# Decoder layer on eight cores: the last head group in two halves of queries, the groups' statistics in two pairs, and the Wo products between their steps

## The chip, the cores and the metric

One Trainium2 chip, all 8 NeuronCores, each running the same program on its own data (a batch element and one half of its tokens). No core talks to another. The metric is the device time of the slowest core in microseconds, one launch.

## What is computed

A decoder layer on x of 4 batches x 256 tokens x 256 features, in fp32: differential attention, a gated layer routed by token id over a context, and a mixture of experts. The change lies in the attention and in what follows it at once:

```
# 16 query heads, 4 key/value heads (REP = 4), two score sets per head
a1, a2 = softmax(causal(q1 k1^T / 4)), softmax(causal(q2 k2^T / 4))
out  = (a1 - lam * a2) @ v                      # 256 tokens x 16 heads x 32
mean, var over the 256 tokens and the 32 features of each head
out  = ((out - mean) * rsqrt(var + 1e-5) * gn_w + gn_b) * 0.8
x    = x + out @ Wo
# then: layernorm, 4 token-routed gated products, residual,
# layernorm, router with top 2 of 8 experts plus a shared expert, residual
```

## The kernel before

The order of the work is written out by hand, engine by engine. Each engine runs its own list strictly in order; semaphores (`a_sum`, `a_pv`, `a_inv`, `g_agg`, ...) tie the lists together. SP's queue holds the loads of weights, all issued at the start, and the store of the result.

**Attention.** The 16 heads are taken in NG = 4 groups of four, g = 0 to 3, one per key/value head. A group passes through these steps. TensorE makes scores of 128 queries at a time (`scores`, L1173); VectorE takes row maxima from them (`maxima`, six reductions a group, L827); GpSimd writes the negated maxima into the stacked queries (`shift`, L420 and L422); TensorE transposes the stack (`shifted`, L1146), ScalarE copies it out; TensorE makes the transposed scores (`scores_t`, L1186 for the mask in the last group, L1188), ScalarE takes the exponentials (L581); GpSimd clears what lies above the diagonal in groups 0 to 2 (L448). TensorE then makes the softmax sums with a matrix of ones (`summed`, L1217 for keys 0 to 127 and all 256 queries, L1220 for keys 128 to 255 and the second half of the queries, into SUM_BANK) and the weighted values (`valued`, L1197 and L1200, into O_BANK). VectorE inverts the sums (`invert`: transpose L833, reciprocal L835, transpose L837), multiplies the values with them (`normalise`, L846) and adds the two score sets (`add_halves`, L851, for groups 2 and 3; GpSimd's `attended` for 0 and 1). In the loops the score products of group g + 1 are mixed with the sums and values of group g - 1, so a pass g of VectorE's loop (from L909 on) holds the maxima of g + 1, then `later_low` (L780), then `invert(g - 1)` and `normalise(g - 1)`, then the rest of the maxima. Scores rotate through three banks: TensorE may write the next only when `maxima` has read the one three before it (`a_max`).

**Group norm.** For each group VectorE takes statistics over the 256 tokens (`group_stats` L860, `group_aggr` L865 into gmv). Two products with small matrices average them over each head's 32 partitions: `group_mean` (L1243, L1245) and, after VectorE has squared the deviations (`group_means`, L872 for one column, L874 and L876 for several), `group_var` (L1250). `group_vars` (L880, L882) reads the result, GpSimd raises it to the power -0.5 (L487, one instruction for all columns of the set), `centred` (L886) subtracts the mean, and y is made by ScalarE for groups 0 to 2 (L642) and by VectorE for group 3 (L966). HALVES cuts the groups into a set of three (0 to 2) and a set of one (3). `own_tokens` on GpSimd (L433, L436) picks this core's half of the tokens in groups 0 to 2; for group 3 ScalarE (L635) and VectorE (L958) do it.

**Wo.** Eight matmuls (L1332, two for each group, as every fp32 product here shows as two) add y @ Wo on top of x_own (L1326) in WO_BANK; xc (L974) reads it and opens the next layer. `warm` (L1097) are filler matmuls with no use but to keep TensorE going. `row_sums` (L855) on VectorE sums x_own's rows and Wo's rows for the next layer norm's mean; they stand in pass g = 3 of the loop.

`low(i)` on GpSimd (L307) makes the low parts of the expert weights; seven of them are spread over the attention. What follows xc (token-routed layer, experts) is not touched.

Of the kernel before, what the change touches and what calls it, by code (L numbers as in the profile page):

```python
# [27 lines left out]
P = 128  # L28
# [4 lines left out]
VW = 2 * DH  # L33
# [32 lines left out]
def build(nc, a, out):  # L66
    ctx = ExitStack()
    with ctx:
# [42 lines left out]
        y = sb("y", [P, NG, P])  # L111
        gstat, gmv = sb("gstat", [P, NG, 6]), sb("gmv", [P, NG, 2])
# [35 lines left out]
        with ExitStack() as attention:  # L148
            def sb_a(name, shape, dt=F32):
                return attention.enter_context(nc.sbuf_tensor(name, shape, dt))  # L150


            sums_t, inv_t = sb_a("sums_t", [P, 2 * T]), sb_a("inv_t", [P, 2 * T])
# [64 lines left out]
        inv = bank[:, SUM_BANK, 0:2 * NU]  # L218
        MEAN_BANK, FIRST_BANK, PAIR_BANK, KT_BANK = 4, (5, 2), (None, 6, 7), (1, 2)
# [90 lines left out]
        HALVES = (slice(0, NG - 1), slice(NG - 1, NG))  # L310
# [3 lines left out]
        def summed_halves(g):  # L314

            return (a_ao, g + 1) if g < ON_POOL else (a_ao_last, g - ON_POOL + 1)
# [25 lines left out]
        def _(pool):  # L342
# [98 lines left out]

            def past(g, i):
# [17 lines left out]
            for g in range(NG):  # L460
# [12 lines left out]
                if g + 1 < NG:  # L473
                    shift(g + 1, 1)
                    past(g, 2)
                if g > 0:
                    own_tokens(g - 1)
                if g > 1:
                    low(g + 1)
# [5 lines left out]
            for k, gs in enumerate(HALVES):  # L485
                pool.wait_ge(g_eps, k + 1)
                pool.tensor_tensor(gtmp[:, 3, gs], gtmp[:, 2, gs], minus_half.to_broadcast([P, gs.stop - gs.start]),  # L487
                                   ALU.pow).then_inc(g_var, 1)
# [29 lines left out]
        def _(act):  # L518
# [115 lines left out]
            act.wait_ge(a_ao_last, NG - ON_POOL)  # L634
# [4 lines left out]
            for g in range(NG - 1):  # L639
                act.wait_ge(g_var, 1)  # L640
# [73 lines left out]
        def _(dve):  # L714
# [137 lines left out]

            def row_sums(loaded, rows, at, n, first=0):
# [13 lines left out]
            def group_means(k, gs):  # L867
# [46 lines left out]
            for g in range(NG):  # L914
# [21 lines left out]
                if g > 0:  # L936
# [156 lines left out]
        def _(pe):  # L1093
# [186 lines left out]
            for g in range(NG - 1):  # L1280
# [21 lines left out]
                if g + 2 < NG:  # L1302
                    for t in range(NT):
                        queries(g + 2, t)
            shifted(NG - 1, 0)
# [3 lines left out]
            shifted(NG - 1, 1)  # L1309
            summed(NG - 2, 1)  # L1310
# [12 lines left out]
            warm(WARM_BANK, 7)  # L1323
            group_mean(1, HALVES[1])
            pe.wait_ge(w_mean, 1)
            pe.matmul(bank[:, WO_BANK, 0:D + 1], ident[:, :], x_own[:, :], start=True, stop=False, skip_group_check=True)  # L1326
            warm(WARM_BANK, 1)
            group_var(1, HALVES[1])
            pe.wait_ge(w_mean, 2)
            for g in range(NG):  # L1330
                pe.wait_ge(*(g_y, g + 1) if g < NG - 1 else (g_y_last, 1))
                last = pe.matmul(bank[:, WO_BANK, 0:D + 1], y[:, g, :], wo[:, g, :], start=False, stop=g == NG - 1,  # L1332
                                 skip_group_check=True)
            last.then_inc(g_wo, 1)
# [214 lines left out]
```

## Time and profile before

| | us |
|---|---|
| median of 3 runs | 97.55 |
| lowest, highest of them | 95.18, 97.72 |
| the profiled execution's own time | 95.14 |
| its span, slowest core | 93.4 |
| spans of the 8 cores | 92.4 to 93.4 |
| mean granted TensorE clock, every core | 1.000 |
| busy in the span: TensorE, VectorE | 85.0, 68.3 |
| busy in the span: GpSimd, ScalarE | 59.7, 48.3 |

The span goes from the first to the last instruction of the core; the execution's own time has 1.7 us around it. Busy time is the union of an engine's instructions. Times in rows are microseconds from the span's start; all rows are of the slowest core, core 1.

### The profile page before, as it was taken

Reading aid. Unit: us, or ns where it says so; the run is one execution under the profiler, and the core shown is the slowest. Engines: PE = TensorE matmul, PEld = TensorE weight load, DVE = VectorE, ACT = ScalarE, POOL = GpSimd, SP = SyncE. Lnnn points to the kernel's source line nnn. Section 1 sums busy time; section 2 is a strip of 40 time slices with the busy share of each in tenths; the row PEclk is TensorE's granted clock in tenths of the full one; section 3 lists DMA queues with packets and bytes.
Section 4 is the critical chain, followed back from the end, with each engine's and each line's share of the span. In section 5 each row is a group of like instructions: output and inputs, shape, how many; then the busy total and the mean of one; then the engine's idle time right before and its main releaser. Section 6 shows DMA issues by size and latency. Waiting matters only on the chain.

```text
span 93.4 us, 1753 instructions; the slowest of 8 cores (92.4 to 93.4 us)
## 1 busy us (share of the span) xinstructions
PE 85.0 (91%) x606; PEld 61.1 (65%) x606; DVE 68.3 (73%) x175; ACT 48.3 (52%) x99; POOL 59.7 (64%) x97
## 2 busy tenths in 40 slices
PE   3998799699779999999999999989899999999970
PEld 1447588477439558945464456759685869999950
DVE  5935886999998589969976999697634586856510
ACT  0503388024996989593766905442591753563300
POOL 5990695403999998799596564559993799700000
DMA  1979999999995000000000000000000000000001
GB/s 25 280 223 287 332 317 307 311 359 317 326 324 171 0 0 0 0 7 4 0 7 0 0 0 0 0 0 7 0 0 0 0 0 4 0 7 0 0 0 56
DMA packets 5393, 8.58 MB, mean 92 GB/s; under 512 B 548, under 2 KB 4229, under 8 KB 5384
## 3 DMA queue, kind: packets, MB, share of 16 engines
q1 hardware_dynamic: 4808, 8.06, 27.4%
q10 hardware_dynamic: 576, 0.41, 1.6%
q8 instruction: 5, 0.08, 0.4%
q14 instruction: 4, 0.03, 0.1%
HBM read 8.33 MB, written 0.13 MB: 91 GB/s over the span
## 4 chain that ended last, share of the span: by engine, by line
PE 78%; DVE 10%; ACT 6%; issue 2%; POOL 1%; DVEq 0%
PE bank L1146 8%; PE bank L1097 7%; PE bank L1188 6%; PE bank L1390 6%; PE bank L1391 5%; PE bank L1173 4%; PE bank L1217 4%; PE bank L1342 4%; PE bank L1351 4%; PE bank L1119 3%; PE bank L1170 3%; PE bank L1197 3%; PE bank L1396 3%; PE bank L1332 2%; PE bank L1220 2%; PE bank L1110 2%
## 5 line engine op out<-in xcount | busy, mean ns | idle before, releaser
L827 DVE TENSOR_REDUCE nmax<-bank 128x2 f32<-128x512 f32 (+1 forms) x24 | 15.3, 681 | 1.5 <-PE bank L1173 1.5
L581 ACT ACTIVATE probs<-bank 128x512 f32<-128x512 f32 x24 | 13.0, 595 | 6.2 <-PE bank L1188 6.2
L307 POOL TENSOR_TENSOR gu_lo<-gu,gu_hi 128x704 fp32r<-128x704 f32 x8 | 13.3, 1684 | 0.5 <-DVE y L966 0.5
L1173 PE MATMUL bank<-kt,qt 128*128 128x256 f32 (+1 forms) x32 | 11.6, 426 | 0.0
L1188 PE MATMUL bank<-qt,kt 128*128 128x512 f32 x24 | 10.1, 459 | 1.0 <-ACT probs L581 0.5
L1097 PE MATMUL bank<-filler 128*128 128x512 bf16 x26 | 8.6, 456 | 1.5 <-DVE filler L731 1.5
L1146 PEld LDWEIGHTS bank<-ident_r,stack_q 128*128 128x128 f32 x64 | 8.5, 190 | 1.8 <-issue 0.6
L1146 PE MATMUL bank<-ident_r,stack_q 128*128 128x128 f32 x64 | 9.1, 275 | 0.3 <-DVE stack_q L780 0.2
L1170 PE MATMUL bank<-mask,ident_b 128*128 128x256 bf16 (+1 forms) x24 | 7.6, 317 | 0.7 <-DVE qt L816 0.7
L448 POOL TENSOR_SCALAR_AFFINE_SELECT probs<-probs 128x512 f32<-128x512 f32 x12 | 7.4, 640 | 0.0
L685 ACT ACTIVATE gate_t<-bank,half_b 128x176 f32<-128x176 f32 (+1 forms) x9 | 3.8, 426 | 6.0 <-PE bank L1396 5.8
L1119 PE MATMUL bank<-w_pairs,xt 128*128 128x256 f32 x24 | 6.3, 390 | 0.6 <-DVE xt L750 0.6
L420 POOL TENSOR_SCALAR stack_q<-nmax 128x8 fp32r<-128x8 f32 x8 | 1.9, 242 | 7.5 <-DVE nmax L827 7.5
L307 POOL TENSOR_TENSOR dn_lo<-dn,dn_hi 128x1024 fp32r<-128x1024 f32 (+1 forms) x3 | 6.5, 2197 | 0.0
L1173 PEld LDWEIGHTS bank<-kt,qt 128*128 128x128 f32 x32 | 6.3, 197 | 0.3
L587 ACT ACTIVATE gu_hi<-gu 128x704 fp32r<-128x704 f32 x8 | 6.2, 790 | 0.0
L1188 PEld LDWEIGHTS bank<-qt,kt 128*128 128x128 f32 x24 | 4.4, 191 | 2.6 <-ACT probs L581 0.8
L570 ACT ACTIVATE qt<-bank 128x512 fp32r<-128x512 f32 x8 | 4.9, 606 | 1.6 <-PE bank L1146 1.6
L1097 PEld LDWEIGHTS bank<-filler 128*128 128x128 bf16 x26 | 2.8, 117 | 4.4 <-issue 2.0
L1390 PE MATMUL bank<-gu_hi,xnt 128*128 128x352 f32 x16 | 5.6, 347 | 0.0
L1027 DVE SCALAR_TENSOR_TENSOR gate_a<-gate_t,bank 128x176 f32<-128x176 f32 (+1 forms) x9 | 3.2, 356 | 3.0 <-ACT gate_t L685 2.9
L1119 PEld LDWEIGHTS bank<-w_pairs,xt 128*128 128x128 f32 x24 | 4.2, 190 | 1.7 <-DMA w_pairs<-dram_w_pairs 1.3
(196 smaller groups left out, 219.9 us busy)
## 6 DMA issues: line engine op xcount, KB each, us to landing
gu<-dram_gu SPq DMA_DIRECT2D x4, 704.0 KB, 14.6
dn<-dram_dn SPq DMA_DIRECT2D x1, 1664.0 KB, 19.9
ct<-dram_ctx SPq DMA_DIRECT2D x1, 1024.0 KB, 10.5
sgu<-dram_sgu SPq DMA_DIRECT2D x1, 712.0 KB, 10.5
w_pairs<-dram_w_pairs SPq DMA_DIRECT2D x2, 256.0 KB, 5.5
wo<-dram_wo SPq DMA_DIRECT2D x1, 512.0 KB, 8.0
xt<-dram_xt SPq DMA_DIRECT2D x1, 256.0 KB, 3.3
w_pairs<-dram_w_pairs ACTq DMA_DIRECT2D x1, 256.0 KB, 5.4
```

What stands on the lines that cost most here:

```text
L307: return engine.tensor_tensor(lo, w, hi.bitcast(F32), ALU.subtract)
L448: pool.affine_select(block, block, [[0, REP], [1, P]], ALU.is_ge, 0.0, base=0, channel_multiplier=-1).then_inc(a_kept, 1)
L581: act.activation(prob(g, s, t, l), ring_bank(k).rearrange("p (h s) -> p h s", h=REP), ACT.Exp, scale=DH ** -0.5).then_inc(a_taken, 1)
L587: act.activation(hi, w, ACT.Copy).then_inc(w_hi, 1)
L827: dve.tensor_reduce(out, score_bank(g, i).rearrange("p (m s) -> p m s", m=n), AX_X, ALU.max, negate=True).then_inc(a_max, 1)
L1097: pe.matmul(bank[:, b, :], filler[:, 0:P], filler[:, :], start=True, stop=True)
L1119: last = pe.matmul(dst, xt[:, c, t * P:(t + 1) * P], w_pairs[:, k, c, :], start=c == 0, stop=c == ND - 1)
L1146: last = pe.matmul(ring_bank(k)[:, h * P:(h + 1) * P], stack_q[:, t, REP * g + h, :, :, :].rearrange("p l v d -> p (l v d)"), ident_r[:, : ...
L1170: pe.matmul(diagonal, ident_b[:, :], mask[:, :].unsqueeze(1).to_broadcast([P, 2 * len(heads), P]), start=True, stop=False, skip_group_chec ...
L1173: last = pe.matmul(o[:, j, :, :], qt[:, REP * g + h, t * P:(t + 1) * P], kt[:, :, g, 0:n], start=False, stop=True, skip_group_check=True)
L1188: pe.matmul(o, kt[:, l, g, s * P:(s + 1) * P], qt[:, REP * g:REP * (g + 1), t * P:(t + 1) * P], start=not masked, stop=True, skip_group_ch ...
L1390: pe.matmul(o, lhs, rhs[0], start=start, stop=False, skip_group_check=True)
```

## The change

The last group (g = 3) is computed in two halves of 128 queries, t = 0 and 1. Half 0 needs only keys 0 to 127, half 1 needs all. Each half has banks of its own for its sums and for its values, its own inversion, normalisation, addition and statistics on VectorE; one aggregate joins the statistics of both. HALVES becomes two pairs of groups, (0, 1) and (2, 3). The first pair's mean and variance products stand in the middle of the last score products, its power on GpSimd ahead of `own_tokens(2)`. The Wo products of groups 0 and 1 stand around the second pair's variance product, those of 2 and 3 behind it and three fillers. `row_sums` of x_own and Wo go from pass 3 to pass 1 of VectorE's loop, and GpSimd's `low(4)` goes up behind `low(3)`.

```diff
-        HALVES = (slice(0, NG - 1), slice(NG - 1, NG))
+        HALVES = (slice(0, NG // 2), slice(NG // 2, NG))
+        LAST_SUM_BANK, LAST_O_BANK = (2, SUM_BANK), (0, O_BANK)
+        last_inv = [bank[:, b, 2 * P:2 * P + NU] for b in LAST_SUM_BANK]
 # GpSimd
+                if g == NG - 1:
+                    deviations(0)
                 if g > 0:
                     own_tokens(g - 1)
-                if g > 1:
-                    low(g + 1)
+                if g == NG - 2:
+                    low(3)
+                    low(4)
...
-            for k, gs in enumerate(HALVES):
-                pool.wait_ge(g_eps, k + 1)
-                pool.tensor_tensor(gtmp[:, 3, gs], gtmp[:, 2, gs], minus_half..., ALU.pow).then_inc(g_var, 1)
+            deviations(1)
 # ScalarE
             for g in range(NG - 1):
-                act.wait_ge(g_var, 1)
+                act.wait_ge(g_var, 1 + g // (NG // 2))
 # VectorE
+            def invert_last(t):
+                dve.wait_ge(a_sum, NG + t)
+                mark(dve.transpose(last_t[:, t, :], bank[:, LAST_SUM_BANK[t], 0:2 * P]))
+                settle()
+                mark(dve.reciprocal(last_inv[t], last_t[:, t, 0:2 * P:VW]))
+                settle()
+                dve.transpose(last_inv_t[:, t, :]..., last_inv[t].unsqueeze(2).to_broadcast([P, NU, VW])).then_inc(a_inv, 1)
...
-                if gs.stop - gs.start == 1:
-                    dve.tensor_scalar(gtmp[:, 1, gs], dev, dev, None, ALU.mult).then_inc(g_dev, 1)
-                    return
                 mark(dve.tensor_copy(gtmp[:, 1, gs], dev))
                 settle()
                 dve.tensor_tensor(gtmp[:, 1, gs], gtmp[:, 1, gs], gtmp[:, 1, gs], ALU.mult).then_inc(g_dev, 1)
...
-                if g == NG - 1:
+                if g == 1:
                     row_sums(s_own, x_own[:, :].unsqueeze(1), 0, 1)
                     row_sums(s_wo, wo, 1, 2)
                     row_sums(s_wo, wo, 3, 2, 2)
+                if g == NG - 1:
+                    group_means(0, HALVES[0])
                 if g > 0:
                     invert(g - 1)
+                    if g == NG - 1:
+                        group_vars(0, HALVES[0])
+                        invert_last(0)
                     normalise(g - 1)
...
-            invert(last)
-            group_means(0, HALVES[0])
-            normalise(last)
-            group_vars(0, HALVES[0])
-            add_halves(last)
-            group_stats(last)
-            group_aggr(last)
+            normalise_last(0)
+            add_last(0)
+            last_stats(0)
             settle()
             dve.wait_ge(gn_ready, 2)
-            dve.wait_ge(g_own, last)
+            dve.wait_ge(g_own, 2)
             centred(0)
             centred(1)
-            group_means(1, HALVES[1])
-            centred(2)
+            invert_last(1)
+            normalise_last(1)
+            add_last(1)
+            last_stats(1)
+            last_aggr()
             dve.wait_ge(g_half, 1)
             mark(dve.scalar_tensor_tensor(own[:, last, :], ...))
+            group_means(1, HALVES[1])
             group_vars(1, HALVES[1])
             settle()
+            dve.wait_ge(g_own, last)
+            centred(2)
             centred(last)
 # TensorE
             shifted(NG - 1, 1)
+            pe.wait_ge(gn_ready, 2)
+            pe.wait_ge(a_max, S_USES * NG)
+            group_mean(0, HALVES[0])
             summed(NG - 2, 1)
+            scores_t(NG - 1, 1, 0)
+            group_var(0, HALVES[0])
+            scores_t(NG - 1, 1, 1)
             valued(NG - 2, 0)
-            for l in range(2):
-                scores_t(NG - 1, 1, l)
             scores_t(NG - 1, 2, 0)
+            last_summed(0)
+            scores_t(NG - 1, 2, 1)
             valued(NG - 2, 1)
-            scores_t(NG - 1, 2, 1)
-            outputs(NG - 1)
-            pe.wait_ge(gn_ready, 2)
-            group_mean(0, HALVES[0])
-            warm(WARM_BANK, 2)
-            group_var(0, HALVES[0])
-            warm(WARM_BANK, 7)
-            group_mean(1, HALVES[1])
+            last_valued(0)
+            last_summed(1)
+            last_valued(1)
+            pe.wait_ge(a_pv_read, NG)
             pe.wait_ge(w_mean, 1)
             pe.matmul(bank[:, WO_BANK, 0:D + 1], ident[:, :], x_own[:, :], start=True, ...)
-            warm(WARM_BANK, 1)
+            pe.wait_ge(a_inv, NG)
+            warm(WARM_BANK, 4)
+            group_mean(1, HALVES[1])
+            pe.wait_ge(w_mean, 2)
+            projected(0)
             group_var(1, HALVES[1])
-            pe.wait_ge(w_mean, 2)
-            for g in range(NG):
-                ...
+            projected(1)
+            warm(WARM_BANK, 3)
+            projected(2)
+            projected(NG - 1).then_inc(g_wo, 1)
```

`normalise_last(t)` multiplies 2 x 128 columns of LAST_O_BANK[t] and waits for `a_inv` and `a_pv` at NG + t; `add_last(t)` and `last_stats(t)` work on 128 columns; `last_aggr` joins both. `last_summed(t)` makes 256 columns for each of the four heads and each key tile that half t needs, `last_valued(t)` 128 columns for each of the two score sets; `last_summed(1)` waits for `a_inv` at 3, `last_valued(1)` for `a_pv_read` at 3. `projected(g)` is the Wo product of one group and waits for its y. `deviations(k)` is the wait for `g_eps` and the power of pair k.

## Rows read from the trace of the kernel before

**Rows 1.** The page, chain that ended last, by engine
```profile
PE 78%; DVE 10%; ACT 6%; issue 2%; POOL 1%; DVEq 0%
```
**Rows 2.** Chain in order of time, 46 to 62 us: start, length, what
```profile
48.45 0.86 PE bank L1197 x16
...
51.56 1.00 PE bank L1217 x8
52.56 0.48 PE bank L1220 x8
...
53.06 0.73 DVE sums_t L833
...
57.28 0.27 PE bank L1243 x2
...
58.64 2.05 PE bank L1332 x8
...
60.72 0.50 DVE xc L974
```
**Rows 3.** Timeline of VectorE, 34 to 46 us and before: start, length
```profile
32.91 0.61 DVE L780 SCALAR_TENSOR_TENSOR stack_q<-qk,rstd_a,stack_q 128x128 fp32r<-128x128 f32 x2 [0.72 <-ACT stack_q L532]
33.44 0.71 DVE L833 STREAM_TRANSPOSE sums_t<-bank 128x512 f32<-128x512 f32 x1
...
35.84 1.88 DVE L827 TENSOR_REDUCE nmax<-bank 128x2 f32<-128x512 f32 x3
```
**Rows 4.** Timeline of VectorE, 46 to 49 us
```profile
46.36 0.39 DVE L855 TENSOR_REDUCE row_sum<-x_own 128x1 f32<-128x256 f32 x1
46.66 1.27 DVE L855 TENSOR_REDUCE row_sum<-wo 128x2 f32<-128x512 f32 x2
48.52 0.72 DVE L833 STREAM_TRANSPOSE sums_t<-bank 128x512 f32<-128x512 f32 x1 [0.59 <-PE bank L1220]
```
**Rows 5.** Timeline of TensorE, 37 to 40 us
```profile
37.67 0.38 PE L1170 MATMUL bank<-mask,ident_b 128*128 128x512 bf16 x1
...
39.13 0.56 PE L1146 MATMUL bank<-ident_r,stack_q 128*128 128x128 f32 x4
```
**Rows 6.** Timeline of GpSimd, 37 to 39 us
```profile
37.80 0.24 POOL L420 TENSOR_SCALAR stack_q<-nmax 128x8 fp32r<-128x8 f32 x1 [0.80 <-DVE nmax L827]
```
**Rows 7.** Timeline of VectorE, 51 to 60 us
```profile
51.13 0.69 DVE L846 TENSOR_TENSOR parts_n<-bank,inv_t 128x512 f32<-128x512 f32 x1 [0.85 <-PE bank L1200]
...
52.85 0.17 DVE L865 BATCH_NORM_AGGREGATE gmv<-gstat 128x2 f32<-128x6 f32 x1
...
54.90 0.41 DVE L876 TENSOR_TENSOR gtmp<-gtmp 128x3 f32<-128x3 f32 x1
...
56.94 0.17 DVE L865 BATCH_NORM_AGGREGATE gmv<-gstat 128x2 f32<-128x6 f32 x1
57.03 0.57 DVE L886 TENSOR_SCALAR own<-own,gtmp,gn 128x128 f32<-128x128 f32 x2
57.59 0.22 DVE L872 TENSOR_SCALAR gtmp<-bank 128x1 f32<-128x1 f32 x1
...
59.58 0.35 DVE L966 TENSOR_SCALAR y<-own,gtmp,gn 128x128 f32<-128x128 f32 x1 [0.29 <-POOL gtmp L487]
```
**Rows 8.** Timeline of VectorE, steps of 256 and of 128 columns elsewhere
```profile
24.71 0.42 DVE L774 TENSOR_TENSOR rope<-bank,table 128x256 f32<-128x256 f32 x1
...
67.15 0.28 DVE L1004 SCALAR_TENSOR_TENSOR hid<-hid,bank 128x128 f32<-128x128 f32 x1
```
**Rows 9.** Sources L487 and L642: duration ns min/median/max, first and last start us
```profile
L487 POOL TENSOR_TENSOR gtmp<-gtmp,const x2: 552/810/1067, 56.1 to 58.9; 128x3 f32<-128x3 f32 x1, 128x1 f32<-128x1 f32 x1
...
L642 ACT ACTIVATE y<-own,gn,gtmp x3: 481/482/496, 57.4 to 58.2; 128x128 f32<-128x128 f32 x3
```
**Rows 10.** Chain in order of time, fillers at the start and in the tail
```profile
1.51 3.59 PE bank L1097 x8
...
55.75 1.53 PE bank L1097 x7
```

More of the change, by code:

```diff
@@ L111, in build @@
         y = sb("y", [P, NG, P])
+        gstat_last = sb("gstat_last", [P, NT, 6])
         gstat, gmv = sb("gstat", [P, NG, 6]), sb("gmv", [P, NG, 2])
@@ L150, in sb_a @@
                 return attention.enter_context(nc.sbuf_tensor(name, shape, dt))
+            last_t, last_inv_t = sb_a("last_t", [P, NT, 2 * P]), sb_a("last_inv_t", [P, NT, 2 * P])
             sums_t, inv_t = sb_a("sums_t", [P, 2 * T]), sb_a("inv_t", [P, 2 * T])
@@ L440, in low, with deviations @@
                 low_piece(pool, i).then_inc(w_lo, 1)
+            def deviations(k):
+                gs = HALVES[k]
+                pool.wait_ge(g_eps, k + 1)
+                pool.tensor_tensor(gtmp[:, 3, gs], gtmp[:, 2, gs], minus_half.to_broadcast([P, gs.stop - gs.start]),
+                                   ALU.pow).then_inc(g_var, 1)
             def past(g, i):
@@ L484, in _ @@
                                        ).then_inc(b_bias, 1)
-            for k, gs in enumerate(HALVES):
-                pool.wait_ge(g_eps, k + 1)
-                pool.tensor_tensor(gtmp[:, 3, gs], gtmp[:, 2, gs], minus_half.to_broadcast([P, gs.stop - gs.start]),
-                                   ALU.pow).then_inc(g_var, 1)
+            deviations(1)
             pool.wait_ge(g_y_last, 1)
@@ L632, in _ @@
             high_piece(6)
-            act.wait_ge(a_ao_last, NG - ON_POOL)
+            act.wait_ge(a_ao_last, 2)
             act.activation(own_part[:, NG - 1, 0, :], ao[:, NG - 1, 0:P], ACT.Copy, scale=const[:, C_OWN0:C_OWN0 + 1]
@@ L851, in add_halves, with normalise_last, add_last, last_stats @@
                 dve.tensor_tensor(ao[:, g, :], parts_n[:, 0, :], parts_n[:, 1, :], ALU.add).then_inc(a_ao_last, 1)
+            def invert_last(t):
[4 more added lines that the diff above has]
+                settle()
+                dve.transpose(last_inv_t[:, t, :].rearrange("p (b r) -> p b r", r=VW),
+                              last_inv[t].unsqueeze(2).to_broadcast([P, NU, VW])).then_inc(a_inv, 1)
+            def normalise_last(t):
+                dve.wait_ge(a_inv, NG + t)
+                dve.wait_ge(a_pv, NG + t)
+                dve.wait_ge(*summed_halves(NG - 2))
+                dve.tensor_tensor(parts_n[:, :, t * P:(t + 1) * P], bank[:, LAST_O_BANK[t], 0:2 * P].rearrange("p (l t) -> p l t", l=2),
+                                  last_inv_t[:, t, :].rearrange("p (l t) -> p l t", l=2), ALU.mult).then_inc(a_pv_read, 1)
+            def add_last(t):
+                cols = slice(t * P, (t + 1) * P)
+                dve.wait_ge(a_pv_read, NG + t)
+                dve.tensor_tensor(ao[:, NG - 1, cols], parts_n[:, 0, cols], parts_n[:, 1, cols], ALU.add).then_inc(a_ao_last, 1)
+            def last_stats(t):
+                dve.wait_ge(a_ao_last, 2 + t)
+                mark(dve.bn_stats(gstat_last[:, t, :], ao[:, NG - 1, t * P:(t + 1) * P]))
+            def last_aggr():
+                settle()
+                apart()
+                dve.bn_aggr(gmv[:, NG - 1, :], gstat_last[:, :, :].rearrange("p t s -> p (t s)")).then_inc(g_agg, 1)
             def row_sums(loaded, rows, at, n, first=0):
@@ L1304, in _, with last_summed, last_valued @@
                         queries(g + 2, t)
+            def last_summed(t):
+                if t == 0:
+                    pe.wait_ge(a_max, S_USES * NG)
+                    pe.wait_ge(*taken(ring_use(NG - 1, S_00 + 1)))
+                else:
+                    pe.wait_ge(a_inv, NG - 1)
+                    pe.wait_ge(*taken(ring_use(NG - 1, S_11 + 1)))
+                cols = slice(t * P, (t + 1) * P)
+                for s in range(t + 1):
+                    for h in range(REP):
+                        src = probs_0[:, (NG - 1) % 2, h, :, cols] if s == 0 else probs_1[:, (NG - 1) % 2, h, :, :]
+                        last = pe.matmul(bank[VW * h:VW * (h + 1), LAST_SUM_BANK[t], 0:2 * P].rearrange("p (l t) -> p l t", l=2),
+                                         ones[:, :], src, start=s == 0, stop=s == t, skip_group_check=True)
+                last.then_inc(a_sum, 1)
+            def last_valued(t):
+                if t == 1:
+                    pe.wait_ge(a_pv_read, NG - 1)
+                cols, weights = slice(t * P, (t + 1) * P), slice(VW * (NG - 1), VW * NG)
+                for s in range(t + 1):
+                    for l, x in enumerate((v, v_second)):
+                        for h in range(REP):
+                            src = probs_0[:, (NG - 1) % 2, h, l, cols] if s == 0 else probs_1[:, (NG - 1) % 2, h, l, :]
+                            last = pe.matmul(bank[VW * h:VW * (h + 1), LAST_O_BANK[t], l * P:(l + 1) * P], x[:, s, weights], src,
+                                             start=s == 0 and l == 0, stop=s == t, skip_group_check=True)
+                last.then_inc(a_pv, 1)
             shifted(NG - 1, 0)
```

11 lines of the change are left out of this document (6 added, 5 removed).

## The prediction

> **What bounds the kernel now.** I read the page's chain first, then the chain in order of time, then each engine's timeline in two places: around 33 to 40 us (second pass of the attention loop) and from 46 us to the end of the Wo products. The chain is TensorE's for 78% of the span [rows 1]; the exceptions that matter here lie behind the last sums. The reader is to see this in it [rows 2]: up to 53.0 us TensorE works without a pause (last group's sums 1.00 and 0.48 us). Then the chain leaves it: VectorE inverts the sums from 53.06, normalises, adds, takes statistics, and the last aggregate ends at 57.11 [rows 7]. From there statistics, mean products, the power on GpSimd and the last y lead to the last two Wo matmuls and to xc at 60.72 [rows 2]. So 53.06 to 60.72 is 7.66 us that VectorE's order sets, and before it TensorE's order sets the pace. Anything that makes TensorE wait before 53, or puts more before VectorE's last aggregate, lengthens the kernel.
>
> I work in the times of the trace of before and add up two delays: one from the moved row sums, one in the tail.
>
> **Part 1: the row sums move from the last pass (g = 3) to the pass g = 1.** They are one reduction of 0.39 us and two that together take 1.27 [rows 4]; from the first's start at 46.36 to the second pair's end at 47.93 it is 1.57. Where they stood they cost nothing: VectorE still sat idle 0.59 us behind them, waiting for the sums [rows 4]. Where they go, there is an idle 0.72 us, but ahead of L780, whose release is ScalarE; the reductions are queued behind L780 and ahead of invert(0), which starts right after it at 33.44, its sums long there [rows 3]. Their inputs were loaded long before. So VectorE's queue moves by the full 1.57: the three maxima of group 2 that began at 35.84 and took 1.88 [rows 3] now begin at 37.41 and end at 38.09, 38.70 and 39.30.
>
> Who waits: TensorE's first score product of group 3 may not overwrite its bank before the first of these maxima; it started at 37.67 [rows 5] and now starts at 38.14 (0.47 late), the second at 38.75 (0.6 late). GpSimd's shift needs the third maximum: it started at 37.80, having waited for it [rows 6], and two steps later (0.53 us) its result was there at 38.33, which left 0.8 us until TensorE used it at 39.13 [rows 5]. Now it starts at 39.38 and is done at 39.91, TensorE goes on at 39.96. That is 0.83 us later than 39.13. Behind it TensorE has no idle stretch up to 53, so it carries the 0.83 to the end. The slack is what turns 1.57 into 0.83. Bounds: 0 (if the slack on all three ways is larger than I read) and 1.57 (nothing hidden). I take **+0.83**.
>
> **Part 2: TensorE's order in the tail.** The last group's products do the same number of columns as before: half 0 takes 0.43 for sums and 0.43 for values (a 1.00 and a 0.86 row halved and measured against the neighbours [rows 2]), half 1 twice 0.86, together 2.6 against 2.7. New ahead of them is the mean product of groups 0 and 1, 0.45 us (two pairs at the pitch of the pair at 57.28 [rows 2]), so group 2's sums begin at 48.25 instead of 47.81, and VectorE's invert(2) at 48.96 instead of 48.52. Then, with the pitches of the old order: group 2's sums to 48.71, a score product (0.23) to 48.98, the variance product (0.25) to 49.2, a score product to 49.43, the first part of group 2's values (0.86 [rows 2]) to 50.3, a masked score product (0.46) to 50.8. There last_summed(0) is issued, visible to VectorE at 51.50 (0.70 later, as for the sums of group 2: 47.81 to 48.52), last_valued(0) visible at 53.0, last_summed(1) at 53.75. last_valued(1) waits for normalise(2), 53.44, just as it is reached.
>
> **Part 3: VectorE's order in the tail.** A half-size step isn't in the trace, so I bound it: from below by half of the full one, from above by the full one. Rows near it decide: 128x256 out of the bank took 0.42 against 0.69 for 512 columns, 128x128 took 0.28 [rows 7, 8]. So a transpose of 256 columns is 0.45, a normalise 0.42, an add or a statistic of 128 columns 0.28; a dependent step follows 0.03 later; the reciprocal is 0.26 at any size, which the small steps around it bear out. invert_last is 0.48 + 0.29 + 0.45 = 1.22 where invert was 1.76; the six steps cost some 1.3 us more as two halves than as one.
>
> The queue now: invert(2) 48.96 to 50.72, the two small reads of the first pair's variances to 50.86, then VectorE *waits*: invert_last(0) stands ahead of normalise(2), and its sums come at 51.50. From there it never waits again:
> 1.25 (invert_last(0)) + 1.81 (normalise, add, statistics, aggregate of group 2, which ran from 51.13 to 53.02 and began behind its own wait [rows 7]) + 1.08 (first half: 0.45 + 0.31 + 0.32) + 0.46 (two centrings at the pitch of the row at 57.03 [rows 7]) + 1.25 (invert_last(1)) + 1.08 (second half) + 0.24 (aggregate) = 7.17, so the last aggregate ends at **58.67**, against 57.11 [rows 7]: **+1.56**. The sums of half 1 lie ready from 53.75 on and wait 2.4 us for VectorE. What was meant to overlap is on one queue.
>
> These rows leave a fixed 0.15 us in every step, whatever its size, and the reciprocal whole; a split pays them twice. The Trainium skill speaks against such a split too (VectorE: DVE Perf Modes, The TRN2 errata): latency is paid per instruction, and many small tiles pay it each. By its cycle table the six extra steps would cost 0.125 us where they read a bank and 0.06 where they don't, 0.56 in all against my 1.3, an estimate that would bring the sum to 97.5; the rows decide.
>
> **Part 4: from the last aggregate to xc.** Before: 57.11 to 60.72, 3.61 us. What changes in it:
> - group_means(1) has two columns and so takes the form of copy and multiply: 0.16 + 0.41 (row L876 [rows 7]) instead of 0.22: +0.35.
> - x_own and a filler went ahead of group_var before and held it 0.5 us; now only projected(0) (two matmuls, 0.26 each by the row of eight in 2.05 [rows 2]) stands there, inside the wait for VectorE: -0.5.
> - The power has two columns; one took 0.55 and three 1.07 [rows 9], so 0.81: +0.26.
> - y of group 2 now needs this second power. ScalarE starts it when the power ends and takes 0.48 [rows 9]; VectorE's y(3) comes 0.08 us sooner (0.11 + 0.35 [rows 7]), and TensorE then does projected(2), 0.52, ahead of projected(3). Before, only projected(3) was left: +0.6. Bounds: 0, if the order of the two could be free, and 1.0.
> Together 4.32, **+0.7**: mean 58.72, means read 59.15 to 59.72, variance product 59.77, read 60.09, power 60.33 to 61.14, y(2) 61.68, projected(2) 61.73, projected(3) 62.25, xc 62.99 (0.74 behind its first matmul, as 59.98 to 60.72 before). Against 60.72 that is +2.27.
>
> The three low parts that GpSimd does in another order (low(4) now ahead of own_tokens(2)) are 1.7 us each and end at 52.2, before add_halves(2) at 53.9 releases own_tokens; they cost nothing. ScalarE has only copies of weights besides. No DMA is moved. Behind xc all engines start from it, and everything moves as one.
>
> **Sum.** +0.83 + 2.27 = +3.1 us. The profiled execution took 95.14 us (span 93.4 and 1.7 around it): **98.2 us**. That execution lies at the lowest of the three runs (95.18); their median is 97.55, 2.4 higher, and a median of the changed kernel could lie as far above my sum.
>
> **Rivals.**
> 1. *Not slower: VectorE keeps up.* If VectorE took up half 1 when its sums land at 53.75, the aggregate would be there 1.22 + 1.08 + 0.3 = 2.6 later, at 56.35, and with 4.3 to xc at 60.65: 95.1, or 94.5 if y(2) is no hindrance, with row sums hidden. It needs the queue ahead of half 1, 7.17 - 2.57 = 4.6 us from 51.50, to shrink to 2.25. For: the chain's idle stretches on VectorE (0.59 and 0.85 us [rows 4, 7]) are there to be filled, and the small steps may overlap. Against: even if every step took its lower bound (half of the full one), it would be 3.9. Chance 0.12; over 2% faster (93.2) 0.04 of it.
> 2. *The row sums are hidden, the tail is not*: 95.14 + 2.27 = 97.4. For: VectorE has a wait near them. Against: it lies on the wrong side of them. Chance 0.14.
> 3. *TensorE's clock falls.* From 56.4 to 58.7 it has nothing, 2.3 us, where fillers and products left next to no pause before. The profile grants a clock of 1.000 over the whole span, but eight fillers at the very start took 3.59 us and seven in the middle 1.53 [rows 10], 0.45 against 0.22 each: the level of 1.2 GHz and that of 2.4. A fall that lasts for as much work as those first eight costs 8 x 0.23 = 1.8, so 100.0. The Trainium skill warns that idle gaps between bursts of matmuls bring the half clock back (TensorE: Matmul & The Clock Gate, Why this matters for your kernels). No row of before shows a gap like it. Chance 0.09.
> 4. *The forecast*: 98.2, its own range 97.3 to 99.2. Chance 0.65.
>
> **How the numbers follow.** A change is told from none here at about 2%, 1.9 us, that is from 97.1 up or 93.2 down. Slower: 0.65 + 0.14 + 0.09 less the low ends of the first two (0.07): 0.81. Within 2%: 0.15. Faster: 0.04. The range for 8 in 10 goes from 96.4 (part 1 hidden and the tail 1.0 cheaper) to 101.0 (rival 3, or a median that lies above the profile as it did before).
>
> **What would show it.** Group 2's maxima (the last three) 1.5 us later; GpSimd's shift then the releaser of TensorE's L1146; TensorE 0.8 late from there on. VectorE busy from 51.5 + 0.8 to the last aggregate near 59.5, 7.2 us; TensorE idle over 2 us ahead of the second group mean, released by VectorE; projected(2) behind ScalarE's y. xc near 63.8. Wrong would be: TensorE on time at 48 us, VectorE waiting for the sums of half 1, or fillers at 0.45 us each behind the gap.

## The result, and the profile after

| | us |
|---|---|
| before, median of 10 runs | 95.25 |
| after, median of 10 runs (lowest, highest) | 101.21 (100.0, 101.52) |
| ratio after / before, 95% interval | 1.059 [1.054, 1.064] |
| forecast, with its range | 98.2 (96.4 to 101.0) |
| profiled execution of after: own time, span of its slowest core | 100.79, 99.0 |

The kernel became slower, by 6.0 us in the medians and by 5.6 us by the ratio. The sign was forecast; 3.0 us of the size were not, and the median lies 0.2 us above the range. In traces of several kernels TensorE's clock also falls on one core or a few between 7 and 17 us, far ahead of all that was changed, and makes such a core 1 to 3 us late, so the ratios leave slow runs out, and where an experiment below gives the time of some of its runs (it says of how many), they are those in which every core kept its clock. Beside these times stands the median span of the cores whose mean granted clock is at least 0.995 (*full-clock cores*).

The first thing to read is each core's span and mean granted clock:

```profile
core 0: 97.5 us, clock 0.983
...
core 4: 99.0 us, clock 0.966
...
core 7: 96.8 us, clock 0.999
```

Before, every core stood at 1.000. Here one core in eight does. Core 7 shows what the change of order costs by itself, 96.8 against 93.4: +3.4 us. Core 4, the slowest, shows what comes on top. The page of core 4, the chain by engine and the line of TensorE's clock (tenths of full speed in 40 slices):

```profile
PE 60%; DVE 21%; ACT 8%; DMA 6%; issue 2%; POOL 1%; ACTq 0%; DVEq 0%
...
PEclk9999999999999999999999995559999999999999
```

VectorE's share of the chain went from 10 to 21% and TensorE's from 78 to 60 [rows 1], and for three slices TensorE has the lower of its two clocks. The chain of core 4 in order of time (start, length, what) shows both places where the path leaves TensorE:

```profile
32.60 0.62 DVE stack_q L792 x2
33.22 1.52 DVE row_sum L899 x3
34.74 0.63 DVE sums_t L845
...
37.13 1.79 DVE nmax L839 x3
38.93 0.61 DVE qt L828
...
40.08 0.39 PE bank L1193 x4
...
52.74 0.46 DVE last_t L868
...
59.95 0.13 DVE gmv L895
...
66.53 0.50 DVE xc L1021
```

The line numbers are those of the kernel after: L899 is the row sums (L855 before), L868 the transpose of a half, L895 the last aggregate, L1290 the mean product, L1410 the Wo product, L1021 xc. The row sums stand between `later_low` and invert(0) now, as forecast, and make the transposes of the query stack (L1193; L1146 in [rows 5]) start late. How late has to be counted on one core, from a step ahead of the place where the row sums act, as the cores do not stand at the same point at the same time. The twelve transposes before them are such a step; TensorE's timeline, first before (core 1), then after (core 7):

```profile
36.24 1.57 PE L1146 MATMUL bank<-ident_r,stack_q 128*128 128x128 f32 x12
```
```profile
36.11 1.58 PE L1193 MATMUL bank<-ident_r,stack_q 128*128 128x128 f32 x12
...
40.10 0.56 PE L1193 MATMUL bank<-ident_r,stack_q 128*128 128x128 f32 x4
```

From the one to the other it was 2.89 us (36.24 to 39.13 in [rows 5]) and is 3.99: 1.10 us late, where 0.83 was forecast.

In the tail everything from 52.74 to 60.08 is VectorE's. Its timeline there on core 7, where the clock did not fall:

```profile
52.93 0.45 DVE L868 STREAM_TRANSPOSE last_t<-bank 128x256 f32<-128x256 f32 x1 [1.17 <-PE bank L1364]
...
54.11 0.69 DVE L858 TENSOR_TENSOR parts_n<-bank,inv_t 128x512 f32<-128x512 f32 x1
...
55.91 0.39 DVE L880 TENSOR_TENSOR parts_n<-bank,last_inv_t 128x256 f32<-128x256 f32 x1
56.34 0.43 DVE L886 TENSOR_TENSOR ao<-parts_n 128x128 f32<-128x128 f32 x1
...
57.14 0.60 DVE L927 TENSOR_SCALAR own<-own,gtmp,gn 128x128 f32<-128x128 f32 x2
57.66 0.44 DVE L868 STREAM_TRANSPOSE last_t<-bank 128x256 f32<-128x256 f32 x1
...
60.05 0.20 DVE L895 BATCH_NORM_AGGREGATE gmv<-gstat_last 128x2 f32<-128x12 f32 x1
...
60.92 0.16 DVE L917 TENSOR_TENSOR gtmp<-gtmp 128x2 f32<-128x2 f32 x1
...
64.30 0.49 DVE L1021 TENSOR_SCALAR xc<-bank 128x256 f32<-128x256 f32 x1 [0.71 <-PE bank L1410]
```

From the first transpose to the aggregate's end VectorE never waits: 60.25 - 52.93 = 7.32 us (forecast 7.17). The second half's transpose starts at 57.66 with no idle time in front of it, although TensorE began that half's sums at 54.24 and had them by 55.29. Half 1 waits for the engine, not the engine for half 1. From the aggregate's end to xc it is 4.05 us (forecast 4.32; before 3.61).

Meanwhile TensorE has nothing. Its timeline on core 4, where the clock fell:

```profile
60.12 0.59 PE L1290 MATMUL bank<-gmv,centre 128*128 128x2 f32 x2 [2.38 <-DVE gmv L895]
...
61.00 1.21 PE L1410 MATMUL bank<-wo,y 128*128 128x257 f32 x2
...
63.29 1.49 PE L1144 MATMUL bank<-filler 128*128 128x512 bf16 x3
```

and on core 7, with the same pause in front:

```profile
60.30 0.38 PE L1290 MATMUL bank<-gmv,centre 128*128 128x2 f32 x2 [2.38 <-DVE gmv L895]
...
60.77 0.68 PE L1410 MATMUL bank<-wo,y 128*128 128x257 f32 x2
...
61.94 0.81 PE L1144 MATMUL bank<-filler 128*128 128x512 bf16 x3
```

The pause is 2.38 us on both (forecast 2.3). Behind it the Wo product of a group takes 1.21 us on core 4 and 0.68 on core 7, three fillers 1.49 and 0.81. The windows of core 4 (busy time and count for each engine, then the granted clock) say how long that lasts:

```profile
58.00:60.00 2.00, 0.00 (x0) 0.00 (x0) 1.83 (x8) 0.28 (x1) 0.00 (x0) 0.98 0.00 0
60.00:62.00 2.00, 1.88 (x6) 1.69 (x7) 0.60 (x4) 0.00 (x0) 0.00 (x0) 0.50 0.03 8
62.00:64.00 2.00, 2.00 (x7) 1.22 (x6) 1.31 (x6) 0.55 (x2) 0.76 (x2) 0.50 0.00 0
64.00:66.00 2.00, 2.00 (x6) 1.49 (x5) 0.46 (x1) 0.62 (x1) 1.62 (x1) 0.50 0.00 0
66.00:68.00 2.00, 1.98 (x9) 0.68 (x7) 1.31 (x4) 0.95 (x2) 0.00 (x0) 0.81 0.00 0
```

From 60 to 66.8 or so the grant is 0.50, the level of 1.2 GHz, and it falls just where the products are the path. xc comes at 66.53, 6.45 us behind the aggregate's end, where core 7 needs 4.05. This is rival 3, on top of the forecast and not in its place. It is the rule and not the exception: of the 96 core spans recorded of this kernel (12 executions), 18 kept the full clock (median 96.7 us), 45 had a mean of about 0.983 (98.0) and 33 of about 0.965 (99.0). Of the kernel before, 169 of 192 kept it (median 93.2); the 23 others have no trace, and a fall like theirs may be among the 78 here too. A run's time is that of its slowest core, so nearly every run pays the largest of these.

### The profile page after: what moved, and what is told of

It reads as the page before. It is cut to its first block, busy times and chain, and to the rows that moved or that the text cites. A ratio compares the mean times of both kernels' runs of the same rounds, so it can differ in the third digit from the quotient of the medians.

```text
span 99.0 us, 1804 instructions; the slowest of 8 cores (96.8 to 99.0 us)
## 1 busy us (share of the span) xinstructions
PE 87.2 (88%) x625; PEld 63.2 (64%) x627; DVE 67.7 (68%) x182; ACT 48.5 (49%) x99; POOL 59.7 (60%) x97
## 4 chain that ended last, share of the span: by engine, by line
PE 60%; DVE 21%; ACT 8%; DMA 6%; issue 2%; POOL 1%; ACTq 0%; DVEq 0%
DMA w_pairs<-dram_w_pairs 6%; PE bank L1193 6%; PE bank L1475 5%; PE bank L1476 5%; PE bank L1235 4%; PE bank L1410 4%; PE bank L1427 4%; PE bank L1436 4%; DVE nmax L839 3%; PE bank L1166 3%; ACT probs L593 3%; PE bank L1220 3%; PE bank L1481 3%; PE bank L1264 2%; PE bank L1217 2%; PE bank L1244 2%
## 5 line engine op out<-in xcount | busy, mean ns | idle before, releaser
L1235 PE MATMUL bank<-qt,kt 128*128 128x512 f32 x24 | 10.6, 463 | 1.3 <-ACT probs L593 0.5
L1193 PEld LDWEIGHTS bank<-ident_r,stack_q 128*128 128x128 f32 x64 | 8.5, 190 | 1.8 <-issue 0.6
L1144 PE MATMUL bank<-filler 128*128 128x512 bf16 x21 | 8.1, 523 | 1.6 <-DVE filler L743 1.5
L1193 PE MATMUL bank<-ident_r,stack_q 128*128 128x128 f32 x64 | 9.1, 275 | 0.2 <-DVE stack_q L792 0.2
```

What stands on the lines that cost most here:

```text
L1144: pe.matmul(bank[:, b, :], filler[:, 0:P], filler[:, :], start=True, stop=True)
L1193: last = pe.matmul(ring_bank(k)[:, h * P:(h + 1) * P], stack_q[:, t, REP * g + h, :, :, :].rearrange("p l v d -> p (l v d)"), ident_r[:, : ...
L1235: pe.matmul(o, kt[:, l, g, s * P:(s + 1) * P], qt[:, REP * g:REP * (g + 1), t * P:(t + 1) * P], start=not masked, stop=True, skip_group_ch ...
```

## The experiments

Two theories stood against each other. **A:** the change costs three separate things on the path, namely row sums, VectorE's two halves and the pairs, and a fourth, the clock, that follows from the pause which the halves make. **B:** what the change adds comes from one of these alone, the others being hidden (rival 2 for the row sums), and the clock is an accident of the runs.

**The row sums back in the last pass.** Only this edit of the kernel after:

```diff
-                if g == 1:
+                if g == NG - 1:
                     row_sums(s_own, x_own[:, :].unsqueeze(1), 0, 1)
```

> The changed kernel (101.2 us, ratio 1.059 to before) with the row sums of x_own and Wo back in pass g = 3 of VectorE's loop. Theory (the moved row sums delay TensorE by some 0.8 us and TensorE's fall to half clock behind its pause costs 2 to 3 us more, each for itself): 0.8 less, about 100.3, ratio 1.05, and a stretch at 0.50 of the granted clock remains. Rival (the row sums are hidden, all of the loss lies in the tail): unchanged within 0.3.

Measured: 100.1, 100.26, 101.16 and 101.68. In the last two a core or two have a mean clock of 0.948 to 0.949, lower than on any core of the kernel after, so the cores tell more: full-clock cores 95.9 against 96.7, -0.8 as expected. The timeline of TensorE on core 3:

```profile
39.12 0.56 PE L1193 MATMUL bank<-ident_r,stack_q 128*128 128x128 f32 x4
...
59.34 0.52 PE L1290 MATMUL bank<-gmv,centre 128*128 128x2 f32 x2 [2.38 <-DVE gmv L895]
```

The transposes are back at 39.12 (39.13 in [rows 5]). The pause in the tail stays at 2.38 us and the clock falls as before, so the row sums cost 0.8 and have nothing to do with the fall.

**Fillers that cover the pause.** The kernel after with 14 instead of 4 fillers ahead of the second mean product:

```diff
-            warm(WARM_BANK, 4)
+            warm(WARM_BANK, 14)
             group_mean(1, HALVES[1])
```

> The changed kernel with 14 filler matmuls instead of 4 ahead of the second pair's mean product, so that TensorE works through the 2.4 us in which it waits for VectorE. Theory (the pause brings the clock to its lower level, 1.2 GHz, and the tail's products then run at half speed on the path): granted clock 1.00 on all cores, 2.2 to 2.7 us less, about 98.7, ratio 1.035; xc near 63.8 as the sum of the prediction had it. Rival (the low clock falls on products that are not on the path, and the tail is late for VectorE's queue alone): under 0.5 less.

```profile
56.74 3.19 PE L1144 MATMUL bank<-filler 128*128 128x512 bf16 x14
60.14 0.38 PE L1290 MATMUL bank<-gmv,centre 128*128 128x2 f32 x2 [0.22 <-DVE gmv L895]
...
60.61 0.68 PE L1410 MATMUL bank<-wo,y 128*128 128x257 f32 x2
```

These rows of TensorE on core 1 show the mean product at the same time as without them (60.14 against 60.12 and 60.30), but at full clock. Measured: 98.91 in one run of four. The other three took 101.51 to 101.6, no less than the kernel after. In the traced one of them (101.59) two cores, 2 and 5, lost the clock, both between 7.5 and 15.6 us, and behind the fillers all eight had it in full; where the other two lost it no trace shows. Full-clock cores are 25 of 32 now, median 96.9, as against 18 of 96. So the fall in the tail costs 101.21 - 98.91 = 2.3 us, as much as lies between the cores at 0.965 and the full-clock cores above (99.0 and 96.7), and it is the pause that makes it: ten matmuls whose results nobody reads take it away.

**Both.**

> Both edits together. Theory (two separate causes): the sum of both savings, about 97.8, ratio 1.025 to 1.03; what is left, 2.3 us, is VectorE's queue and the tail's new order. Rival (one of the two only shifts the phase at which the clock falls, so that one saving contains the other): no less than the better of the two.

Measured: 97.91 in one run of four (the others 100.27 to 100.99), full-clock cores 95.85. The two edits add up: 1.0 below the 98.91 of the fillers alone. 97.9 - 95.2 = 2.7 us are left for the halves and the pairs, where 2.3 were expected.

**The row sums moved in the kernel before.** The same one-line edit the other way round:

```diff
-                if g == NG - 1:
+                if g == 1:
                     row_sums(s_own, x_own[:, :].unsqueeze(1), 0, 1)
```

> The kernel before with only the row sums moved to pass g = 1. Theory: 0.8 us more than before, ratio 1.008 to 1.010; VectorE's last three maxima of group 2 are 1.6 later, and TensorE's transposes of group 2 start 0.8 later. Rival (hidden): ratio 1.000 to 1.002.

Measured: 96.4 and 96.48 in two runs of four (the others 97.44 and 97.52) against 95.2, +1.2; full-clock cores 94.25 against 93.2: +1.05. Both are more than the 0.8 expected. TensorE's timeline (core 5):

```profile
36.59 1.57 PE L1146 MATMUL bank<-ident_r,stack_q 128*128 128x128 f32 x12
...
38.45 0.39 PE L1170 MATMUL bank<-mask,ident_b 128*128 128x512 bf16 x1 [0.28 <-DVE nmax L827]
...
40.24 0.50 PE L1188 MATMUL bank<-qt,kt 128*128 128x512 f32 x1 [0.33 <-DVE qt L816]
40.58 0.56 PE L1146 MATMUL bank<-ident_r,stack_q 128*128 128x128 f32 x4
```

From 36.59 to 40.58 it is 3.99 us, the same as in the kernel after, against 2.89 before. Here the prediction's Part 1 had the wrong releaser. The transposes do not wait for GpSimd's shift: TensorE already stands in front of them, at a transposed score product that waits for VectorE's copy of the queries (`qt`, L816), and that copy is queued behind the very maxima that the row sums push back. That wait comes right after another for the maxima (0.28). The slack of 0.74 us that I read between the shift and TensorE was there, but not on this way.

**The two centrings out of the way.** VectorE waits before the first half's sums; between the halves it centres groups 0 and 1. This kernel (a_both besides) puts the two centrings into that wait:

```diff
                         group_vars(0, HALVES[0])
+                        settle()
+                        dve.wait_ge(gn_ready, 2)
+                        dve.wait_ge(g_own, 2)
+                        centred(0)
+                        centred(1)
                         invert_last(0)
...
             last_stats(0)
-            settle()
-            dve.wait_ge(gn_ready, 2)
-            dve.wait_ge(g_own, 2)
-            centred(0)
-            centred(1)
```

> Both edits of a_both, and the two centrings of groups 0 and 1 taken out of VectorE's queue between the halves and put into its wait ahead of invert_last(0), where it stood idle 1.17 us. Theory (from the first half's sums on VectorE's queue alone sets the time of the last aggregate): 0.5 us less than a_both (97.9), about 97.4; the aggregate comes 0.5 earlier counted from the start of last_t. Rival (TensorE's or ScalarE's part of the halves is late as well, and VectorE would only wait longer): unchanged, an idle stretch on VectorE ahead of last_t of half 1.

Measured: 97.59 to 97.65 in four runs of eight (the others 98.5 and 100.12 to 100.33), ratio to before 1.026 [1.020, 1.033]; against 97.91 it is 0.3 lower, less than the 0.5 expected. The rows of core 1 say why: both centrings, the first of them alone, and GpSimd's two low parts at that time.

```profile
50.58 1.69 DVE L927 TENSOR_SCALAR own<-own,gtmp,gn 128x128 f32<-128x128 f32 x2
```
```profile
50.58 1.43 DVE L927 TENSOR_SCALAR own<-own,gtmp,gn 128x128 f32<-128x128 f32 x1
```
```profile
48.59 3.34 POOL L312 TENSOR_TENSOR gu_lo<-gu,gu_hi 128x704 fp32r<-128x704 f32 x2
```

The same two instructions took 0.60 us between the halves. Here they take 1.69, longer than the wait of 1.17 that was to hide them. It is not that both are slower: the first takes 1.43 us and ends at 52.01, 0.08 us after GpSimd's low parts (51.93), and the second takes its usual 0.34.

**The last group in one piece, pairs kept.** The reverse of the split, nothing else of the change undone but what the two kernels above undo (8 fillers are enough for the shorter wait):

```diff
-                        invert_last(0)
...
-            normalise_last(0)
-            add_last(0)
-            last_stats(0)
-            invert_last(1)
-            normalise_last(1)
-            add_last(1)
-            last_stats(1)
-            last_aggr()
+            invert(last)
+            normalise(last)
+            add_halves(last)
+            group_stats(last)
+            group_aggr(last)
...
-            last_summed(0)
 +            valued(NG - 2, 1)
             scores_t(NG - 1, 2, 1)
-            valued(NG - 2, 1)
-            last_valued(0)
-            last_summed(1)
-            last_valued(1)
-            pe.wait_ge(a_pv_read, NG)
+            outputs(NG - 1)
...
-            warm(WARM_BANK, 4)
+            warm(WARM_BANK, 8)
```

> a_both with the last group in one piece again, as before the change (sums and values in one bank each, one inversion), but the statistics still in two pairs with the first pair's products in the middle of the last scores, and the centrings of groups 0 and 1 in VectorE's wait. Theory (the split costs what the sum of the prediction says, some 1.3 us of double steps and 0.46 of centrings, less what TensorE does meanwhile): 1.8 to 2.0 less than a_both, about 96.0; the last aggregate 3.8 us behind the start of the last inversion's transpose; what is left against before (95.2) is 0.7, the pair products on TensorE and two Wo products behind the last power. Rival (the split is neutral, the pairs cost it all): 97.5 or more.

Measured: 96.28 (96.21 to 96.51, 4 runs), ratio 1.011 [1.005, 1.017]; all cores at full clock in all four runs. That is 1.6 below the 97.91 of both edits, where 1.8 to 2.0 were expected. Its VectorE timeline on core 4:

```profile
52.40 0.68 DVE L858 TENSOR_TENSOR parts_n<-bank,inv_t 128x512 f32<-128x512 f32 x1
...
54.20 0.68 DVE L845 STREAM_TRANSPOSE sums_t<-bank 128x512 f32<-128x512 f32 x1
...
57.68 0.17 DVE L909 BATCH_NORM_AGGREGATE gmv<-gstat 128x2 f32<-128x6 f32 x1
...
61.91 0.49 DVE L1017 TENSOR_SCALAR xc<-bank 128x256 f32<-128x256 f32 x1 [0.71 <-PE bank L1401]
```

One piece takes 57.68 - 54.20 = 3.48 us from the transpose to the aggregate. In the kernel after (core 7, rows above) the two pieces take 1.18 (52.93 to 54.11), 1.23 (55.91 to 57.14) and 2.39 (57.66 to 60.05), together 4.80. The difference, 1.32, is what the split costs by the rows; by the runs it is 97.6 - 96.28 = 1.3 against the kernel with the centrings in the same place. The two agree, and nothing of it is won back by starting earlier. What is left over before, 1.1 us (0.7 expected), belongs to the pairs and to what came with them, the new order of the Wo products and of GpSimd's low parts; none of these was tried by itself. The rows put it as follows: TensorE does their mean and variance products inside the last score products, so group 2's normalisation starts at 52.40 instead of 51.13 (0.9 from TensorE, the rest from the held centrings), and from the aggregate's end to xc it is 4.06 instead of 3.61; 0.4 comes back because the small reads of the first set (0.41 for L876 [rows 7]) are gone from between the steps of group 3. Together these make 1.3 on this core, against 1.1 by the runs.

**A version of the kernel before that takes the one thing worth having.** Part 4 read that x_own's product and a filler hold up the last variance product by 0.5 us. This is the kernel before with x_own's product ahead of the mean product, among fewer fillers:

```diff
-            warm(WARM_BANK, 7)
-            group_mean(1, HALVES[1])
+            warm(WARM_BANK, 5)
             pe.wait_ge(w_mean, 1)
             pe.matmul(bank[:, WO_BANK, 0:D + 1], ident[:, :], x_own[:, :], ...)
-            warm(WARM_BANK, 1)
+            group_mean(1, HALVES[1])
             group_var(1, HALVES[1])
```

> The kernel before with x_own's product and one filler taken from between the last mean and variance products; x_own goes among the fillers ahead of the mean product. Theory (they hold the last variance product 0.5 us, the one gain of the change in the tail): 0.5 less than before, ratio 0.994 to 0.996; VectorE's read of the variance comes 0.6 behind its square instead of 1.1. Rival (y of groups 0 to 2 and their Wo products end last then): under 0.2.

Measured: 94.6 to 94.82 in seven runs of twelve (the others 96.12 to 97.35), ratio 0.993 [0.988, 0.997]; full-clock cores 92.7 against 93.2. VectorE on core 6:

```profile
59.13 0.35 DVE L966 TENSOR_SCALAR y<-own,gtmp,gn 128x128 f32<-128x128 f32 x1 [0.29 <-POOL gtmp L487]
...
60.27 0.49 DVE L974 TENSOR_SCALAR xc<-bank 128x256 f32<-128x256 f32 x1 [0.20 <-PE bank L1331]
```

y stands 0.45 us earlier than in [rows 7], and xc too (60.72 in [rows 2]). It is the fastest kernel of this study, though the gain is below what an ordinary measurement would tell apart.

**The kernel before without its fillers.** If a pause brings the clock down, it must do so in the kernel before as well. This takes out its ten fillers in the tail (2, 7 and 1):

```diff
-            warm(WARM_BANK, 2)
             group_var(0, HALVES[0])
-            warm(WARM_BANK, 7)
...
-            warm(WARM_BANK, 1)
             group_var(1, HALVES[1])
```

> The kernel before without the ten fillers between the last values and the Wo products; nothing else differs, so TensorE has two pauses of 0.7 and 1.4 us there in place of fillers. Theory (it is idle time on TensorE, not the split as such, that brings the lower clock): stretches at 0.50 of the granted clock on several cores, behind the tail, and 1 to 3 us more. Rival (pauses this short do nothing; only the change's 2.4 us does): granted clock 1.000 on the undisturbed cores, time as before within 0.3.

Measured: median of 7 runs 97.69, ratio 1.023 [1.018, 1.029]. Only 6 of 56 core executions keep the full clock, with a median span of 92.65; the fillers themselves cost no more than that 0.5 us. 22 have a mean of about 0.982 (94.4), 25 of about 0.964 (95.5) and 3 one below 0.95. TensorE on core 7, one of those three, whose clock had been low from 7.8 to 14.6 us as well:

```profile
57.92 0.38 PE L1250 MATMUL bank<-gtmp,blk 128*128 128x3 f32 x2 [0.53 <-DVE gtmp L876]
59.73 0.59 PE L1243 MATMUL bank<-gmv,centre 128*128 128x1 f32 x2 [1.42 <-DVE gmv L865]
...
60.60 1.21 PE L1324 MATMUL bank<-x_own,ident 128*128 128x257 f32 x2
```

and the windows of the same core, whose granted clock (0.75 and 0.50) is the third column from the end:

```profile
58.00:60.00 2.00, 0.58 (x4) 0.49 (x4) 1.93 (x9) 0.41 (x2) 1.06 (x1) 0.75 0.00 0
60.00:62.00 2.00, 2.00 (x9) 1.81 (x9) 0.90 (x4) 1.96 (x4) 0.00 (x0) 0.50 0.00 0
```

Pauses of 0.53 and 1.42 us, with two small products between them, are enough. Theory B's accident is ruled out: taken out of one kernel and put into the other, the same cover moves the clock both ways.

Set side by side, the kernels form a ladder in which each step is one part of the change, by the run times above (98.91 and 97.91 are single runs):

| kernel | us | step |
|---|---|---|
| before | 95.2 | |
| + pairs (centrings in the wait, 8 fillers) | 96.28 | +1.1 |
| + the split | 97.6 | +1.3 |
| + centrings between the halves (14 fillers) | 97.91 | +0.3 |
| + row sums in pass 1 | 98.91 | +1.0 |
| + 4 instead of 14 fillers: the kernel after | 101.21 | +2.3 |

## Why the prediction was right and where it was wrong

**The size, and the clock (rival 3).** The forecast of 98.2 is that of a TensorE that keeps its clock; 98.9 was measured for that. What made it miss by 2.3 of the 3.0 us is the choice to treat the clock as an alternative with a chance of 0.09 and not as a consequence of Part 3. Its conditions were all on the page: I had the pause (2.3 forecast, 2.38 measured), the two levels and a price (1.8; measured 2.3 in the median). The prediction even names this as what would show it wrong, fillers at 0.45 us each behind the gap: on core 4 three of them took 1.49 us. "No row of before shows a gap like it" was taken as a reason against, when it was the very thing that the fillers of before were there to ensure. The warning of the Trainium skill (TensorE: Matmul & The Clock Gate, Why this matters for your kernels) that gaps between bursts of matmuls bring the half clock back agrees in kind with these runs, which show it for shorter gaps than the page speaks of: 78 of 96 core spans of the kernel after lost the full clock, and 23 of 192 of the kernel before. The rival's own number, 98.2 + 1.8 = 100.0, was the nearest of the four.

**Part 1, the row sums.** The sign and the chain of waits up to the maxima were right. The term of 0.83 measured 1.0 and 1.2 by runs, 0.8 and 1.05 by full-clock cores, and 1.10 in the rows of both kernels that have the sums in pass 1. The releaser was named wrong: VectorE's copy of the queries, not GpSimd's shift, as the moved row sums in the kernel before show. Rival 2, that they are hidden, is excluded.

**Part 2, TensorE's order.** The first half's sums were expected at VectorE 0.64 us after its last small read, at 52.3 with Part 1; they were there at 52.93 on core 7, behind 1.17 us of waiting: 0.6 late. Group 2's first values took 1.00 us on the chain where I counted 0.86, and small waits came between the score products. Of these 0.6 us Part 1's error is 0.27, core 7 is itself 0.13 ahead of the core of before at its twelve transposes, and the rest, some 0.5 us, is cost that the sum doesn't hold.

**Part 3, VectorE's queue.** This step carried the forecast and held: no idle time from the first transpose to the aggregate, half 1's sums waiting, 7.32 us against 7.17. Within it, the reciprocal of a half took 0.21, not 0.26; the add of the first half 0.43 where 0.28 was taken (that of the second, of the same shape, 0.29, when GpSimd had nothing to do); the centrings 0.60 where 0.46 was. The price of the split was put at 1.3 and measured at 1.3. The cycle table of the Trainium skill that I set against it made 0.56, and the measurement decides against it. The same section (VectorE: DVE Perf Modes, The TRN2 errata) has for an fp32 add of two tensors (N + 151) cycles at 0.96 GHz: by estimate 0.42 us for 256 columns and 0.29 for 128. The trace agrees with that one: 0.42 for the second half's multiply of 256 (0.39 for the first's), 0.29 for the second half's add of 128. Rival 1, that VectorE keeps up, is excluded.

**Part 4, the way to xc.** 4.05 us against 4.32 forecast: the multiply of two columns took 0.16 (L917, above) and not the 0.41 of three, and the power of two columns 0.71 instead of 0.81. The rest, x_own out of the way of the variance product (0.5, borne out by the 0.45 of b_xown) and the second y in a row, came as worked out.

The errors of the four parts without the clock are +0.27, +0.46, +0.15 and -0.27, and core 7's own lead -0.13: xc at 64.30 on core 7 where 63.8 was written. That the sum comes so near owes something to luck: three terms were too small by 0.9 together, and the fourth was too large by 0.3. The measured cause of the 6.0 us is thus not the one that I took for likeliest alone, but it and the one I gave the least room.

Open: why the clock falls for one length of time on some cores and for another on others, and why 18 in 96 escape with the same 2.38 us pause. No run here tells.

## What to carry to other kernels

Splitting a step to overlap it with its producer helps only when the engine that runs it has idle time between the pieces; add up its queue from the first piece's arrival first, because here it paid 1.3 us of fixed costs and started nothing earlier. Whenever an edit opens a pause on TensorE ahead of products that are on the path, count the clock as part of that edit's cost, and size the fillers to the new wait: ten more gave back 2.3 of the 6.0 us in the one run of four that kept its clock elsewhere. A reduction that is free in one idle gap is not free in another: look what stands between it and the gap's releaser, and at every instruction queued behind it that another engine waits for.

## What the runs showed of the hardware that was not expected

- **A pause of 1.42 us, with another of 0.53 shortly before it, brings TensorE to 1.2 GHz** (core 7 above); 50 of 56 core spans lost the full clock with them, 78 of 96 with a pause of 2.38 us in the kernel after, and 23 of 192 in the kernel before, which has neither. The loss comes in steps and not in a spread: mean clocks of about 0.983 and 0.965 and spans 1.3 and 2.3 us above those of full-clock cores in the kernel after. A run of eight cores takes the largest, so what strikes some cores in each run becomes a nearly constant cost of the run.
- **A step of VectorE can be held until an instruction of GpSimd ends.** A tensor_scalar of 128x128 fp32 that began beside GpSimd's tensor_tensor of 704 columns took 1.43 us and ended 0.08 us after it; the next one took 0.34. It was so in both kernels that had the centrings there. Two smaller cases look alike: the multiply of three columns in the kernel before (0.41 [rows 7], against 0.16 for two in the kernel after) ended at 55.31, where GpSimd's low part ended at 55.30, and the add of the first half (0.43 against 0.29) was under way when a tensor_tensor of GpSimd ended. That it is GpSimd's work that does it was not tried by itself. A step moved into a gap of its own engine can be held there by another's.
